# TensorE's steady turns written out one by one, while four other queues keep their loop

## The edit

TensorE's loop of 13 turns becomes 13 written-out passes with constant counts, in the same order and with the same matmuls. VectorE, ScalarE, GpSimd and the DMA queue of SyncE keep their loop.

```diff
         at_loop = dict(done)
+        WRITTEN_OUT = passes_of(range(1, steps - 2), dict(at_loop))
         for series in SERIES:
             done[series] += TURNS_OF_LOOP * len(series)
...
-            with pe.Fori(0, TURNS_OF_LOOP) as it:
-                go(pass_in_loop(it, Values(pe, it)))
-            for r in AFTER:
+            for r in WRITTEN_OUT + AFTER:
                 go(r)
```

## What the kernel has to compute

```python
x = L0(ctx, x)          # attention over ctx, gelu MLP, self-attention
x = L1(x, ctx, ctx)     # elu features, K'V, one normalised product
# L2
q = ln(x);  x = x + mha(q, q)
x = x + mha(ln(x), ln(ctx))
h = ln(x);  top 2 of 8 experts by softmax gates
x = x + sum(gate_e * (gelu(h @ fc1_e.T + b1_e) @ fc2_e.T + b2_e))
# L3
x1 = ln(x + causal_attention(x, x))
x2 = ln(x1 + attention(x1, ctx))
x  = ln(x2 + relu(x2 @ W1 + b1) @ W2 + b2)
```

## The kernel as it stood

| | us |
|---|---|
| median of 3 runs | 2975.25 |
| lowest, highest | 2970.26, 2976.3 |
| span of the profiled execution | 2971.0 |
| TensorE busy (matmuls) | 2549.8 (86%) |
| TensorE weight loads | 1768.4 (60%) |
| ScalarE busy | 1583.4 (53%) |
| VectorE busy | 1544.0 (52%) |
| GpSimd busy | 557.9 (19%) |
| TensorE busy from 440 to 2640 us | 1993.42 of 2200.00 |

### One profiled run, no edit

How to read it: one execution, slowest core, us unless ns; L and a number is a source line. 1 busy time by engine, 2 the same in 40 slices (tenths; PEclk the granted TensorE clock), 3 DMA queues, 4 the chain that set the end, 5 groups by cost and what they waited for, 6 DMA issues and landing times. The chain is left out here.

```text
span 2971.0 us, 73548 instructions
## 1 busy us (share of the span) xinstructions
PE 2549.8 (86%) x28640; PEld 1768.4 (60%) x28640; DVE 1544.0 (52%) x4513; ACT 1583.4 (53%) x2379; POOL 557.9 (19%) x726
## 2 busy tenths in 40 slices
PE   4656989898998989898998999898998989897975
PEld 3334747575665757565665757576665757565643
DVE  3343454647365564637466564737466563735232
ACT  1324554656555565656556565656556565654542
POOL 2111112112222222112222211112222211221111
PEclk9656889999999999999999999899999999998987
DMA  2100010101011111101011110101111010101010
GB/s 107 32 15 18 16 27 18 32 22 42 23 28 31 33 25 25 31 22 42 23 27 32 25 28 23 38 22 32 33 27 32 18 31 22 42 17 26 6 30 16
DMA packets 103791, 84.73 MB, mean 29 GB/s; under 512 B 15004, under 2 KB 102685, under 8 KB 102945
## 3 DMA queue, kind: packets, MB, share of 16 engines
q1 hardware_dynamic: 103457, 79.92, 11.5%
HBM read 14.21 MB, written 4.19 MB: 6 GB/s over the span
## 5 line engine op out<-in xcount | busy, mean ns | idle before, releaser
L966 DVE TENSOR_REDUCE smax<-by_query_banks 128x8 f32<-128x616 f32 (+1 forms) x512 | 515.9, 1008 | 309.4 <-PE by_query_banks L1295 306.9
L762 ACT ACTIVATE probs<-by_key_banks 77x1024 f32<-77x1024 f32 (+1 forms) x512 | 518.2, 1012 | 220.2 <-PE by_key_banks L1317 218.0
L1232 PEld LDWEIGHTS by_key_banks<-moe_w,hid 128*128 128x128 f32 x4096 | 486.8, 195 | 23.0 <-issue 9.2
L1232 PE MATMUL by_key_banks<-moe_w,hid 128*128 128x128 f32 x4096 | 491.5, 278 | 0.0
L744 ACT ACTIVATE hid<-by_query_banks,cols 128x512 f32<-128x512 f32 x512 | 337.2, 686 | 252.7 <-PE by_query_banks L1223 250.9
L1365 PE MATMUL weighed_bank<-probs,values 128*32 128x128 f32 x8192 | 356.4, 296 | 3.1 <-ACT probs L762 2.5
L1295 PE MATMUL by_query_banks<-k_int,q_int 32*128 32x128 f16 (+1 forms) x4096 | 198.0, 219 | 144.3 <-DVE smax L966 99.5
L1295 PEld LDWEIGHTS by_query_banks<-k_int,q_int 32*128 32x128 f16 x4096 | 118.1, 99 | 315.0 <-issue 210.5
L1365 PEld LDWEIGHTS weighed_bank<-probs,values 128*32 128x32 f32 x8192 | 207.0, 115 | 92.5 <-issue 40.9
L1221 PE MATMUL by_query_banks<-moe_hi,moe_w_hi 128*128 128x512 f16 x512 | 198.1, 387 | 48.5 <-issue 45.2
L1317 PE MATMUL by_key_banks<-q_int,k_int 32*128 32x128 f16 x4096 | 219.5, 230 | 4.9 <-ACT probs L762 4.3
(11 more groups left out here) (240 smaller groups left out, 4033.5 us busy)
## 6 DMA issues: line engine op xcount, KB each, us to landing
q_int<-q_nat SPq DMA_DIRECT2D x256, 128.0 KB, 2.7
k_int<-k_nat SPq DMA_DIRECT2D x128, 128.0 KB, 2.7
k_int<-k_nat SPq DMA_DIRECT2D x128, 77.0 KB, 2.4
x_tok<-in_x SPq DMA_DIRECT2D x17, 256.0 KB, 3.0
q_int<-m_sb SPq DMA_DIRECT2D x256, 4.0 KB
out<-res SPq DMA_DIRECT2D x16, 256.0 KB, 2.3
ctx_tok<-in_ctx SPq DMA_DIRECT2D x17, 154.0 KB
hid<-in_moe_w SPq DMA_DIRECT2D x1, 2048.0 KB
```

The source lines that it names most:

```text
L762: act.activation(probs[h % 2][0:nk], by_key[0:nk], ACT.Exp, scale=DH ** -0.5)\
L966: dve.tensor_reduce(smax[h // 2 % 2][:, pair, :], scores, AX.X, ALU.max, negate=True)\
L1232: last = pe.matmul(B[e % 2][:, seq_tok(b)], hidden[e % 2][:, c, seq_tok(b)], moe_w2[:, e, c, :], start=(c == 0), stop=(c == CHUNKS - 1))
```

## Forecast, written ahead of the run

TensorE, busy about nine tenths of the steady turns, was taken to set the pace. Branches 36.4 us plus clock 10 us, less about 2 us for ScalarE waits, gave 44 us: 2931 us forecast, range 2905 to 2950 us.

## Timing with the edit

Run time went down by 1.2%.

| | before | after |
|---|---|---|
| median of 4 runs, us | 2972.76 | 2944.73 |
| lowest, highest | 2969.05, 2976.3 | 2930.99, 2946.77 |
| span of the profiled execution | 2971.0 | 2944.9 |
| mean granted TensorE clock of that execution | 0.926 | 0.918 |

The ratio of the times is 0.9877 with a 95% interval from 0.9847 to 0.9906: the change makes the kernel about 37 us faster (28 to 45 us). The medians stand 28 us apart. With the executions made later, the kernel before has a median of 2975.4 us in 24, and three written-out programs (this one and two of the experiments, with the register instructions kept and with short branches) have 2944.2 us in 12: 31 us apart. The change added one line above TensorE's program, so L1221 of before is L1222 of after.

The account below looks back on a forecast made before the run.

Parts of the forecast that it names:

- The 12 idle pieces are the branches back: TensorE before a turn's first expert matmul: 12 idle pieces nobody ends, 3.03 us each, are the loop's branches; 36.4 us gained.
- For the register additions I count nothing: Register additions behind TensorE's waits: a few us at most, since in attention TensorE waits for VectorE's maxima and ScalarE.
- Code that is never repeated may stall TensorE in mid-turn: Strongest counter-case: fetching 13 turns' code stalls TensorE over 3 us a turn; at 4 us, near 2990 us; slower: 0.04.
- The clock gives back another 10 us at the turn's start, and ScalarE takes 2 us: Turn's start: clock staying up returns 1.7 us a turn, counted half, 10 us; new ScalarE waits cost about 2 us.

## Afterwards

### Why the prediction was right, and which term was missing

I had forecast 2931 us with a range of 2905 to 2950 us: 36.4 us from twelve branches, 10 us from a clock that no longer falls behind them, less 2 us for new waits on ScalarE. Measured: 2944.73 us from 2972.76 us, ratio 0.9877 (0.9847 to 0.9906). The main cause is the branch back: TensorE's loop branches 12 times to code so far behind that it has to be fetched again, and each time the branch lasts 3.4 to 4.3 us and the matmuls stand for about 3.0 us. The mechanism was right; the sum came out above the middle of the measured gain (44 us against 37, 28 to 45 us) because it lacked a loss later in the turn.

- **"The 12 idle pieces are the branches back": right.** After the change the idle time that nobody ends before the first expert matmul is 8.8 us in one piece, from 45.2 us in 13. From the last matmuls of a turn to its first expert matmul the 12 turns are 38.3 us shorter. A loop of two rounds with one register instruction in its body, put at the same 12 places of the written-out program, has branches of 0.21 to 0.35 us and leaves the time at 2943.88 us. With bodies of up to 1,281 instructions the branch is as cheap (0.21 to 0.24 us); with 1,793 instructions it takes 3.41 us. The loop's own body has 3,784. VectorE's, ScalarE's and GpSimd's have 415, 273 and 93 and branch in 0.05 to 0.06 us, which is why they could stay.
- **That the branch waits for code: shown by the queue that carries instructions.** It moves a piece of 16,384 bytes inside each of the 12 long branches, and inside the one of 3.41 us, and none inside the branches of up to 1,281 instructions. In all it moved 253 pieces with the loop and 235 in a written-out program with nearly the same number of executed instructions, so the loop fetches code that it had fetched before. The Trainium skill ("Runtime: NRT & Kernel Launch", section "Instruction fetch mechanics") says that a taken branch whose target isn't in the current window of two pages forces a fetch of the target's page before execution goes on; it gives pages of 256 instructions and TensorE room for 2,048. The traces agree that there is a fetch, and with neither size: 1,281 instructions back are far outside two such pages and cost nothing extra, 1,793 are within 2,048 and cost 3.41 us. Where between 1,281 and 1,793 the step lies was not measured.
- **"For the register additions I count nothing": right.** Written out but with the counts still computed by register instructions (1,534 single ones, 1,547 in the loop), the kernel took 2942.1 us, ratio 0.9879 (0.9854 to 0.9903).
- **"Code that is never repeated may stall TensorE in mid-turn": did not happen.** Of idle time that nobody ended, the changed kernel's list of waits shows the piece of 8.8 us, which was there before, and one of 0.2 us.
- **"The clock gives back another 10 us at the turn's start, and ScalarE takes 2 us": near in the net, by luck; both terms were too small.** In 8 of the 12 turns before, the first 30 matmuls took 5.6 to 5.9 us, with the clock at 1.2 GHz behind the gap (granted 0.57 in the turn of 946.76 us); in the 4 others they took 4.24 us. At full clock everywhere that is 13.0 us less. After the change the clock stays at full rate (granted 1.00), and all 12 take 4.83 us, 7.1 us more in all than 4.24 us each, because ScalarE's table load now ends after TensorE asks for its result. Together -6.0 us, against the -8 us of my sum. The turn's start as a whole earned 44.3 us in the two profiled executions, where I had forecast 44.
- **The missing term: what happens later in the turn.** I treated the fall of the clock behind the branch as something that only comes back. In the two profiled executions 22.5 of the 44.3 us went again. The largest part is the clock: from matmul 500 to 700, where TensorE waits 2 us for VectorE's first maxima and runs at 1.2 GHz behind that wait, the 12 turns were 14.8 us longer. This holds beyond the one pair: three written-out programs took 241.6 to 249.5 us there, two with the loop 231.9 and 234.7 us. A second part is a late transfer of `q_int` from 1200 to 1300, 4.9 us here and 4.3 to 5.9 us over the same programs. The 5.0 us from 260 to 330 are scatter: the other traces don't repeat them. With 13 matmuls per turn whose results nobody reads, put into the waits at the first scores, the stretch from 500 to 700 took 208.0 us with the loop and 206.1 us written out, and the late transfer was gone too; the kernels took 2934.76 and 2893.06 us. So with these losses filled the written-out turns are worth 41.7 us, and without it the 28 to 37 us that were measured. That the difference between these two figures is real is likely and not certain: the interval of the measured gain reaches to 45 us.
- How much is given back differs from run to run: the changed kernel took 2930.99 us at a mean granted clock of 0.927, and 2946.77 us at 0.918. Why the clock falls in one turn and not in the next, with the same matmuls and waits, is open; so is whether the missing gap makes the later falls more frequent by itself or by shifting when they come, and why the transfer comes late.

### What to carry to other kernels

Look for idle pieces that nobody ends, count them, and compare the count with the loop's turns; then look at the duration of the branch itself, engine by engine. Here the loop cost time only on the engine whose body had 3,784 instructions, so it was enough to write out that engine's program and leave the others' loops, with 93 to 415. Before adding up the gain on a TensorE-bound kernel, read the granted clock stretch by stretch: a wait of 2 us ahead of a busy stretch can cost more in slow matmuls than in idle time (at the first scores a turn took 21.12 us, and 16.21 us with fillers), and the fillers were worth 41 to 52 us, more than the change itself. And compare more than one execution of each kernel before a part of the sum is put down to a cause.

### What the runs showed of the hardware that was not expected

- The price of a taken branch on TensorE is a step, not a slope: 0.21 to 0.24 us from 9 to 1,281 instructions back, 3.41 us at 1,793, each measured once.
- The fetch can be seen: a piece of 16,384 bytes of the instruction queue starts 1.0 to 1.8 us after the start of each long branch of the loop, and the branch ends 3.4 to 4.3 us after its start. No branch of up to 1,281 instructions has one inside it.
- A prefetch hint for the branch at the head of the turn (13 of them, 0.036 us each) changed nothing: the branches' median stayed at 3.69 us and the time at 2977.71 us.
- Filling 13 matmuls a turn into waits brought 41 us with the loop and 52 us without, while TensorE's busy time fell from 2556.8 to 2535.2 us with 208 more matmuls.
- Between executions of the same program the mean granted clock moved from 0.914 to 0.934 and the time from 2991.45 to 2953.53 us (the kernel with the hint, 10 runs), a spread as large as the effect under study.
